# A vision tower's expert stage on raw residuals: the token scale moved from the rows to the logits and dispatch weights

## The edit

The rows `xn` are no longer made: the residuals `h1` are transposed and multiplied with slots from which the mean over channels is taken (`center_slots`), and the token scale comes onto the logits (`scale_rows`, `scaled_logits`) and onto the dispatch weights (`dispatch_out`, now on VectorE). The mean of the slot inputs is taken off with one further column. The unit of the expert bias comes out of the Gelu itself, through a bias of 8 and a mask of 1/8. Each image's output has a PSUM bank of its own; for images 1, 3, 5 and 7 the residual is carried into the bank by a product with the identity and ScalarE copies the sum out, and the last store is issued by ScalarE. The order of the queues is rewritten from the inverse transforms on.

```diff
-        mask[32 * (n % 4):32 * (n % 4) + HID + 1, n // 4, n, :] = 1.0
-        one[32 * (n % 4) + HID] = 1.0
+        mask[32 * (n % 4):32 * (n % 4) + HID, n // 4, n, :] = 1.0
+        mask[32 * (n % 4) + HID, n // 4, n, :] = 1.0 / BIAS_UNIT
...
-        Y = (V[0], V[1], I, J)
+        Y = (V[0], V[1], I, J, S[0], A[0], S[1], A[1])
...
+            def centering():
+                pool.wait_ge(s_early, 16)
+                pool.wait_ge(s_fill, 1)
+                nc.gpsimd.tensor_tensor(center[:, :], ident[0:CH, 0:CH], others[:, :], ALU.add).then_inc(s_center, 1)
...
             crossed(5)
+            crossed(6)
             roots(0)
-            crossed(6)
             crossed(7)
...
-            def unit(n):
-                act.wait_ge(s_shift2, norm_of(NORMS2, n) + 1)
-                for c in range(2):
-                    last = nc.scalar.activation(xn[:, n, c, :], h1[:, n, c, :], ACT.Identity,
-                                                bias=shift2[:, n, c:c + 1], scale=scale2[:, n, c:c + 1])
-                last.then_inc(s_xn_act, 1)
...
+            def output_out(n):
+                act.wait_ge(s_Y, n + 1)
+                nc.scalar.copy(h1[:, n, :, :], halves_of(Y[n], HALF, DIM)).then_inc(s_o_act, 1)
...
+            turned_tokens(6)
             logits_out(0)
+            turned_tokens(7)
+            logits_out(1)
             dispatch_exp(0)
             combine_exp(0)
             dispatch_exp(1)
             combine_exp(1)
             load_table(ACT.Gelu, 1)
+            combine_out(0)
+            slots_out(0)
             slots_out(1)
             gelu(0)
+            combine_out(1)
+            gelu(1)
             y_out(0)
             y_out(1)
+            output_out(1)
+            output_out(3)
+            output_out(5)
+            output_out(7)
+            store_last()
...
+            def scaled_logits(g):
+                dve.wait_ge(s_lr, g + 1)
+                dve.wait_ge(s_row, FFN[g][-1] + 1)
+                m = 32 * len(FFN[g])
+                nc.vector.tensor_tensor(lg[g][0:m, :], F[g][1][0:m, 0:TOK], lr[g][0:m, :], ALU.mult).then_inc(s_lg, 1)
...
+            def dispatch_out(g):
+                dve.wait_ge(s_dp, g + 1)
...
+                nc.vector.tensor_tensor(d_t[g][:, :, :].rearrange("p c (b m) -> p c b m", b=b),
+                                        halves_of(F[g][0], HALF, 32 * b).rearrange("p c (b m) -> p c b m", b=b),
+                                        scale2[:, im, :].rearrange("p b c -> p c b").unsqueeze(3).to_broadcast(
+                                            [HALF, 2, b, 32]), ALU.mult).then_inc(s_dt, 1)
...
+            moments2(5)
+            scaled_logits(0)
+            slot_max(0)
             unit_scale(3)
             unit_scale(4)
             unit_scale(5)
             combine_sub(0)
+            scaled_logits(1)
+            dispatch_out(0)
+            slot_max(1)
             slot_recip(0)
-            slot_max(1)
+            combine_sub(1)
             slots_normed(0)
-            combine_sub(1)
             slot_recip(1)
+            dispatch_out(1)
             combine_norm(0)
             slots_normed(1)
...
+            def scale_rows(n):
...
+                for c in range(2):
+                    at = c * HALF
+                    last = mm(F[g][1][32 * b:32 * b + 32, at:at + HALF],
+                              scale2[:, n, c:c + 1].to_broadcast([HALF, 32]), ident[0:HALF, 0:HALF])
+                last.then_inc(s_row, 1)
...
+            def carry(n):
...
+                for c in range(2):
+                    mm(Y[n][0:HALF, c * DIM:(c + 1) * DIM], ident[0:HALF, 0:HALF], h1[:, n, c, :],
+                       start=(c == 0), stop=False)
...
+            inverse(7)
+            turn_tokens(5)
+            project(6)
+            logits(0)
+            scale_rows(0)
+            scale_rows(1)
             keep_warm(4, before_combine=True)
-            inverse(7)
-            project(6)
+            turn_tokens(6)
+            project(7)
+            scale_rows(2)
+            scale_rows(3)
+            keep_warm(5, before_combine=True)
+            turn_tokens(7)
+            carry(3)
+            logits(1)
+            turn_logits(0)
+            scale_rows(4)
+            keep_warm(1, before_combine=True)
+            scale_rows(5)
+            keep_warm(3, before_combine=True)
+            turn_dispatch(0)
+            scale_rows(6)
+            scale_rows(7)
+            keep_warm(6, before_combine=True)
+            turn_logits(1)
+            slot_inputs(0)
+            turn_dispatch(1)
             keep_warm(8, before_combine=True)
+            slot_inputs(1)
...
```

More of the change, by code:

```diff
@@ L46 @@
 HID = DIM // NE
+BIAS_UNIT = 8.0
 FFN = ((0, 1, 2, 3), (4, 5, 6, 7))
@@ L53 @@
 LN_EPS, L2_EPS = 1e-5, 1e-6
-ACT_UNITS = 5
+ACT_OUT = (1, 3, 5, 7)
 DVE_CROSS = (0, 4)
@@ L88, in tables @@
     mask = np.zeros((128, 2, NE, NP))
-    one = np.zeros((128, 1))
     for n in range(NE):
-        mask[32 * (n % 4):32 * (n % 4) + HID + 1, n // 4, n, :] = 1.0
-        one[32 * (n % 4) + HID] = 1.0
+        mask[32 * (n % 4):32 * (n % 4) + HID, n // 4, n, :] = 1.0
+        mask[32 * (n % 4) + HID, n // 4, n, :] = 1.0 / BIAS_UNIT
     out = {"ident": np.eye(128), "fwd": forward, "inv": inverse, "headb": heads,
-           "mask": mask.reshape(128, 2, SLOTS), "one": one}
+           "mask": mask.reshape(128, 2, SLOTS)}
     return {n: np.ascontiguousarray(a, dtype=np.float32) for n, a in out.items()}
 PACKED = (("fwd", HALF, 2 * HALF), ("ident", 128, 128), ("inv", HALF, 2 * TOK), ("headb", HALF, 6 * HALF),
-          ("slots", CH, 2 * SLOTS), ("scale", CH, 1), ("mask", 128, 2 * SLOTS), ("one", 128, 1),
+          ("slots", CH, 2 * SLOTS), ("scale", CH, 1), ("mask", 128, 2 * SLOTS),
           ("w_dn", CH, 2 * NE * 32), ("w_up", 128, 2 * DIM), ("b_dn", 128, 2))
@@ L184, in build @@
         slots_n = sb("slots_n", [CH, 2, SLOTS])
+        slots_c = sb("slots_c", [CH, 2, SLOTS])
+        center = sb("center", [CH, CH])
+        others = sb("others", [CH, CH])
         halves = sb("halves", [128, 2, 2, 2])
@@ L224, in build @@
         scale2 = sb("scale2", [HALF, IMAGES, 2])
-        shift2 = sb("shift2", [HALF, IMAGES, 2])
-        xn = sb("xn", [HALF, IMAGES, 2, DIM])
-        xn_t = [sb(f"xn_t{i}", [CH, 2, TOK]) for i in range(QI)]
+        h1_t = [sb(f"h1_t{i}", [CH, 2, TOK]) for i in range(QI)]
         groups = range(len(FFN))
+        lr = [sb(f"lr{g}", [128, TOK]) for g in groups]
         lg = [sb(f"lg{g}", [128, TOK]) for g in groups]
@@ L241, in build @@
         hid = [sb(f"hid{g}", [128, 2, QI * NP]) for g in groups]
-        hid1 = [sb(f"hid1_{g}", [128, 2, QI * NP]) for g in groups]
         hid_blk = [sb(f"hid_blk{g}", [128, 2, len(FFN[g]), NE, NP]) for g in groups]
@@ L264, in build @@
         s_fill, s_slot, s_slotpow = [sem(n) for n in ("s_fill", "s_slot", "s_slotpow")]
+        s_center, s_smean, s_slotc, s_row, s_lr = [sem(n) for n in (
+            "s_center", "s_smean", "s_slotc", "s_row", "s_lr")]
+        s_o_act = sem("s_o_act")
         s_warm, s_chi, s_clo, s_xhi, s_xlo, s_xlo_pool, s_emb, s_h = [sem(n) for n in (
@@ L276, in build @@
             "s_own", "s_cross", "s_u", "s_inv", "s_sine", "s_mix", "s_proj", "s_h1")]
-        s_st2, s_mv2, s_root_in, s_root, s_n2, s_s2, s_shift2 = [sem(n) for n in (
-            "s_st2", "s_mv2", "s_root_in", "s_root", "s_n2", "s_s2", "s_shift2")]
-        s_xn, s_xn_act, s_xt, s_xnt = [sem(n) for n in ("s_xn", "s_xn_act", "s_xt", "s_xnt")]
+        s_st2, s_mv2, s_root_in, s_root, s_n2, s_s2 = [sem(n) for n in (
+            "s_st2", "s_mv2", "s_root_in", "s_root", "s_n2", "s_s2")]
+        s_xt, s_xnt = [sem(n) for n in ("s_xt", "s_xnt")]
         s_lp, s_lg, s_dmax, s_dexp, s_drec, s_dp, s_dt = [sem(n) for n in (
@@ L284, in build @@
             "s_lt", "s_cmax", "s_csub", "s_cexp", "s_csum", "s_crec", "s_cn", "s_cp", "s_ct")]
-        s_xsp, s_xsn, s_xst, s_xs, s_dnp, s_gelu, s_hid1, s_blk, s_upp, s_y, s_Y = [sem(n) for n in (
-            "s_xsp", "s_xsn", "s_xst", "s_xs", "s_dnp", "s_gelu", "s_hid1", "s_blk", "s_upp", "s_y", "s_Y")]
+        s_xsp, s_xsn, s_xst, s_xs, s_dnp, s_gelu, s_blk, s_upp, s_y, s_Y = [sem(n) for n in (
+            "s_xsp", "s_xsn", "s_xst", "s_xs", "s_dnp", "s_gelu", "s_blk", "s_upp", "s_y", "s_Y")]
         s_o = sem("s_o")
@@ L348, in store @@
             def store(n):
-                sp.wait_ge(s_o, n + 1)
+                if n in ACT_OUT:
+                    sp.wait_ge(s_o_act, ACT_OUT.index(n) + 1)
+                else:
+                    sp.wait_ge(s_o, n // 2 + 1)
                 sp.dma_start(out_v[:, n, :, :], h1[:, n, :, :]).then_inc(s_stored, 16)
@@ L369, in _ @@
             sp.dma_start(pack_sb[:, LATE:], pack[:, LATE:]).then_inc(s_pack, 16)
-            for n in range(IMAGES):
+            for n in range(IMAGES - 1):
                 store(n)
@@ L452, in _ @@
             sums(6)
+            centering()
             sums(7)
```

(154 more changed lines are left out.)

73 lines of the change are left out of this document (22 added, 51 removed).

## What the kernel has to compute

```python
h = _L0_tok_ref(x, W, b)                     # patches: 64 x 196 tokens x 192
h = h + _L0_attn_ref(_layernorm(h), ...)     # softmax over tokens, circular convolution, projection
h = h + _L0_ffn_ref(_layernorm(h), ...)

def _L0_ffn_ref(X, slot_params, scale, W_down, b_down, W_up, b_up):
    Xn = l2_normalize(X, axis=-1)
    sp = l2_normalize(slot_params, axis=1) * scale          # 8 experts x 4 slots
    logits = jnp.einsum('bmd,dnp->bmnp', Xn, sp)
    D = jax.nn.softmax(logits, axis=1)                       # dispatch: over tokens
    C = jax.nn.softmax(logits.reshape(b, m, n * p), axis=2).reshape(b, m, n, p)   # combine: over slots
    X_tilde = jnp.einsum('bmd,bmnp->bnpd', Xn, D)
    H = gelu(jnp.einsum('bnpd,ndh->bnph', X_tilde, W_down) + b_down)
    Y_tilde = jnp.einsum('bnph,nhd->bnpd', H, W_up) + b_up
    return jnp.einsum('bnpd,bmnp->bmd', Y_tilde, C)
```

## Baseline

| | before |
|---|---|
| median of 3 runs | 101.41 us |
| the profiled execution's own time | 101.76 us |
| its span on the slowest core, first to last instruction | 100.0 us |
| spans of the 8 cores | 98.0 to 100.0 us |
| TensorE, VectorE, ScalarE, GpSimd busy | 91.0, 68.3, 47.9, 45.1 us |
| products of `keep_warm` on TensorE, 58 to 92 us, busy | 13.1 us |
| granted TensorE clock by the 40 slices | 0.9 or more until the last slice |
| stores | 8 of 147 KB |

### One profiled run, no edit

The page is one execution under the profiler, slowest core; times in us unless marked ns, Lnnn a source line. Parts: engine busy times, 40 slices in busy tenths (PEclk is TensorE's granted clock), DMA queues, the critical chain, the costliest instruction groups (busy, mean ns, idle before and its releaser), DMA issues.

```text
span 100.0 us, 2475 instructions; the slowest of 8 cores (98.0 to 100.0 us)
## 1 busy us (share of the span) xinstructions
PE 91.0 (91%) x945; PEld 85.2 (85%) x945; DVE 68.3 (68%) x221; ACT 47.9 (48%) x118; POOL 45.1 (45%) x54
## 2 busy tenths in 40 slices
PE   5979999299999999999999999999999999979930
PEld 5969999199999999988988989999999987957720
DVE  0066874798449985835286748999997983883870
ACT  0575462948448309494563312111189775873100
POOL 4000003296994987394059944689666410000000
PEclk9999999999999999999999999999999999999995
DMA  2989999999600000000000000000000000000384
GB/s 62 205 220 272 283 292 305 328 247 337 246 13 3 0 7 0 0 3 0 0 7 0 0 0 0 3 0 7 0 3 0 0 7 0 0 7 0 106 238 138
DMA packets 4955, 8.34 MB, mean 83 GB/s; under 512 B 480, under 2 KB 4064, under 8 KB 4944
## 3 DMA queue, kind: packets, MB, share of 16 engines
q1 hardware_dynamic: 4944, 8.20, 27.6%
HBM read 6.99 MB, written 1.20 MB: 82 GB/s over the span
## 4 chain that ended last, share of the span: by engine, by line
PE 68%; DMA 9%; SPq 6%; DVE 5%; ACT 5%; issue 1%; DVEq 0%; ACTq 0%
PE bank L1025 64%; DMA x_raw<-in_x 9%; SPq L346 4%; PE bank L1191 3%; DVE h L862 2%; DVE x_lo L685 1%; ACT L580 1%; SPq L353 1%; ACT x_hi L474 1%; DVE hid_blk L856 1%; ACT hid L569 1%; DVE spec_lo L729 1%; ACT xs_t L562 1%; DVE hid L850 1%; ACT spec_hi L498 0%
## 5 line engine op out<-in xcount | busy, mean ns | idle before, releaser
L1025 PE MATMUL bank<-w_tok_hi,x_hi 128*98 128x192 f32 x96 | 23.3, 258 | 2.6 <-DVE x_lo L685 1.8
L1025 PE MATMUL bank<-w_tok_lo,x_hi 128*98 128x192 f32 x96 | 22.7, 252 | 0.0
L1025 PE MATMUL bank<-w_tok_hi,x_lo 128*98 128x192 f32 x96 | 22.7, 252 | 0.0
L1025 PEld LDWEIGHTS bank<-w_tok_hi,x_hi 128*98 128x98 f32 x96 | 15.2, 163 | 3.5 <-DVE x_lo L685 2.0
L388 POOL TENSOR_TENSOR rstd<-var,neg_halves 98x2 f32<-98x2 f32 (+1 forms) x7 | 7.6, 1080 | 17.7 <-issue 13.6
L1025 PEld LDWEIGHTS bank<-w_tok_lo,x_hi 128*98 128x98 f32 x96 | 15.0, 163 | 0.0
L1025 PEld LDWEIGHTS bank<-w_tok_hi,x_lo 128*98 128x98 f32 x96 | 15.0, 163 | 0.0
L1025 PE MATMUL bank<-w_tok_hi 128*98 128x192 f32 x97 | 14.4, 273 | 0.0
L412 POOL TENSOR_TENSOR u_spec<-v_own,v_cross 98x384 f32<-98x384 f32 x8 | 8.2, 1025 | 8.4 <-DVE v_own L751 8.0
L1025 PE MATMUL bank<-w_p,mix 96*98 96x192 f32 (+1 forms) x64 | 11.9, 327 | 0.0
L1025 PEld LDWEIGHTS bank<-w_tok_hi 128*98 128x98 f32 x97 | 10.9, 164 | 1.0 <-issue 0.9
(11 more groups left out here) (113 smaller groups left out, 203.4 us busy)
## 6 DMA issues: line engine op xcount, KB each, us to landing
x_raw<-in_x SPq DMA_DIRECT2D x5, 588.0 KB, 11.0
x_raw<-in_x SPq DMA_DIRECT2D x9, 196.0 KB, 6.1
out<-h SPq DMA_DIRECT2D x8, 147.0 KB
w_tok<-in_w_tok SPq DMA_DIRECT2D x3, 192.0 KB, 4.3
pack<-in_pack SPq DMA_DIRECT2D x1, 514.0 KB, 11.8
pack<-in_pack SPq DMA_DIRECT2D x1, 428.8 KB, 13.0
w_p<-in_w_p SPq DMA_DIRECT2D x1, 192.0 KB, 11.1
pack<-in_pack SPq DMA_DIRECT2D x1, 162.0 KB, 9.3
```

The source lines that it names most:

```text
L1025: return nc.tensor.matmul(dst, lhsT, rhs, start=start, stop=stop)
```

## Timing with the edit

New time over old: 1.0143, so slower.

The change made the kernel slower: 103.34 us median (102.45 to 104.50) against 101.35 us (100.94 to 101.60) for the kernel before, a ratio of 1.0143 with a 95% interval of 1.0088 to 1.0197. The profiled execution took 102.45 us; its cores' spans are 99.7 to 100.7 us, against 98.0 to 100.0 us. The ratio is worked out from undisturbed runs alone and leaves out the highest of the four, 104.50 us, which was disturbed.

The account below looks back on a forecast made before the run. A single chain of dependent steps in the expert stage, not any engine's load, was taken to set the time. Savings of 2.2, 1.3 and 0.5 us made 4.0, less about 1 for stores: 98.5 us, range 97.0 to 100.5.

Parts of the forecast that it names:

- Losses ahead of the last residual cancel: Before image 7's residual: transposes in TensorE's queue and copies between ScalarE's sine copies roughly cancel against removed shift operations.
- The second slot inputs come 2.2 us sooner: Expert stage: transposing the residual itself leaves only the token scale to await; second slot inputs at 84.3 us, not 86.55.
- From the second slot inputs to the second expert output's copy, 1.3 us off: Gelu table loads while ScalarE waits, two small additions go, second Gelu no longer behind first output copy: about 1.3 us.
- The outputs save 0.5 us: Last outputs: a bank for each and ScalarE's half save about 0.5 us, net of the carried products.
- The stores give back 1 us: After the last output: stores lose about 1 us of the gain, as 1.2 MB leaves in a shorter stretch.
- The way to slower: Fewer dummies: gaps behind logits lower the clock, TensorE's tail steps take about twice as long, 102.6 us; slower chance 0.08.

## Review

### Why the prediction was wrong

It forecast 98.5 us (97.0 to 100.5), faster at 82 in 100; the kernel took 103.34 us, a ratio of 1.0143 to the kernel before. The main cause of its being slower is the price of the token scale's new way on TensorE. Sixteen products lay the scale along the logits' columns ("scale rows"); those of the last two images stand in TensorE's queue behind the first dispatch transpose, and the second group's logits wait for them. With the sixteen left out, the kernel took 101.18 us, a ratio to the kernel before of 0.9966 (0.9938 to 0.9993): the outputs came 1.74 us sooner, which is more than the 1.12 us by which the changed kernel's first output is late. The rows do not account for the whole way to 98.5 us: without them the span ends 0.75 us ahead of the kernel before, where the forecast had about 3 us. The other steps below took the rest. The times count from GpSimd's first spectrum sum, which the change does not touch.

- **Losses ahead of the last residual cancel: wrong by 1.64 us.** The residual of image 7 starts at 27.29 instead of 25.65. Its projection stands in TensorE's queue behind image 6's transpose, which waits until ScalarE has copied image 4's transpose, and that copy waits until the first group's logits have read the buffer that it writes. In the trace the logits end at 74.96, the copies start at 75.11, the transpose at 75.74 and the projection at 76.09. With the projections put ahead of this work, the residual started at 26.03. That did not help the end, 104.9 us, since the moved work then stood behind the projections: 10.79 us from the last projection to the first slot inputs, against 7.95 us. The scale rows and the dummy products (`keep_warm`) in this stretch were free: with all the scale rows left out, or with 27 dummies left out, the residual came no sooner (27.29 and 27.30), and TensorE waited for the copy instead. The first of the products that carry a residual into an output's bank cost 0.42 us here: with the four of them gone, the residual started at 26.87.
- **The second slot inputs come 2.2 us sooner: they come 0.44 us later.** Counted from the last residual they come 1.20 us sooner, so the shortened chain (transpose without waiting for the scale) is real. The step that failed is the one that summed the scale's multiplication, maximum and exponential by VectorE's and ScalarE's queues and left TensorE's queue, and the row products in it, out: image 7's scale is ready at 80.85 us in the trace, its row is laid in the pair at 82.58, and the logits are scaled at 83.27. The 27 dummies from image 6's projection to these slot inputs add to it; with them alone left out the slot inputs came 1.07 us sooner on the seven cores that kept their clock.
- **From the second slot inputs to the second expert output's copy, 1.3 us off: right in size, with a price left out.** It is 5.74 us instead of 6.97, 1.23 us off. Nearly all of it is the second Gelu: before, it started 1.27 us behind the expert products that it reads (89.99 to 91.26), after 0.09 us (89.72 to 89.81). The Gelu table is loaded at 85.54 us, beside other engines' work; before, 0.95 of its 1.28 us lay in the stretch where the prediction put all of it. The price is the first group's: its output copy now comes behind both groups' expert products, and from the second slot inputs to the first output it is 6.56 us instead of 5.88. This is read from the traces; no run separates it.
- **The outputs save 0.5 us: wrong in sign.** From that copy to the last output it is 3.68 us instead of 3.25. The sum set the new way against five outputs behind the copy, but after the change all eight stand behind it; before, three were added ahead of or beside it. Against eight outputs on VectorE, each with its own bank, the split does save: those took 4.63 us. The last image's carried residual, between the other combinations and its own on TensorE, takes 0.82 us of the 3.68 (93.35 to 94.17).
- **The stores give back 1 us: mis-sized, and the wrong end was watched.** The tail behind the last output grew by 1.66 us, 3.12 to 4.78. The sum was made for the last output, which came 0.36 us sooner, but the end goes with the first output: from its start to the end lie 7.46 us before and 7.65 us after, as the stores drain at about 250 GB/s. With all outputs back on VectorE and the carried residuals gone, the last output ended 0.42 us later and the first started 0.52 us sooner, and the kernel took 102.27 us, a ratio of 1.0058. With half the bytes stored in both kernels the end's loss fell from 1.30 to 0.65 us. How the rest divides between the store queue's issue and the later outputs was not separated.
- **The way to slower was another one.** A fall of the granted clock was named, at 102.6 us; in the changed kernel it stays at 1.00 from 71 to 92 us, so that this figure lies near the measured time is chance.

By the last output these steps add up to the end's loss: 1.64 - 1.20 - 1.23 + 0.43 + 1.66 = 1.30 us. By the first output, which the end went with, they are 1.64 - 1.20 + 0.68 = 1.12 us, and 0.18 us lie behind it.

### What to carry to other kernels

Where an engine fills its gaps with dummy work, its queue looks full before and after a change; write down which real products will stand ahead of each step of the chain, in order, and what each of them waits for. A product that replaces a dummy at a gap is free, as the first scale rows were, and one in front of a waiting step is not, as the last ones were. When outputs drain at the DMA's rate, forecast the first output, and shorten the work ahead of it; the last output alone tells little. A scale that is moved from rows to another axis has to be turned onto that axis, and that turning belongs in the sum.

### What the runs showed of the hardware

Without the 27 dummy products, core 7's granted clock fell to 0.55 in the window from 86 to 88 us and 0.50 from there to 96 us, that is from 2.4 to the lower level of 1.2 GHz, after TensorE had been busy 1.43 and 1.24 us of the two windows of 2 us ahead. Core 1, with the same busy times, kept 1.00. Core 7's first output came at 45.60, 4.27 us behind the other cores'. So the same gaps can cost nothing on seven cores and some 4 us on the eighth, and the slowest core is the metric. In three more of that kernel's five runs, two or three cores had the low clock, and not always the same ones. The Trainium skill, "TensorE: Matmul & The Clock Gate", Part 1, says that a gate lets through part of TensorE's clock pulses by how busy the array has lately been. Core 7's trace agrees (0.50), and core 1's shows that equal busy shares need not end alike.

The last store was issued by ScalarE's queue and the others by SyncE's, and the drain stayed at 240 to 267 GB/s. The Trainium skill, "DMA: Bandwidth & Descriptors", Rules for kernel authors, says that spreading transfers over several issuing engines brings no bandwidth and saves only issue time. The trace agrees as far as one store of eight can show it: 7.65 us from the first output to the end, against 7.46 us with one queue.
